# Context products in two pieces for three, and another set of first matmuls, in a two-layer graph attention kernel

## The chip, the cores and the metric

The kernel runs on the eight cores of one Trainium2 chip. Each core takes one of the eight batch entries and does the whole computation for it; the cores exchange nothing. The metric is the device time in microseconds of the slowest core.

## The reference, cut to what matters

Two layers of multi-head attention over 1024 nodes with 128 features, 4 heads of 32 features each. The first clips the scores and gives masked pairs the value -10, the second leaves masked pairs out. A residual and a layer norm follow each.

```python
# layer 1 (after layer 0, whose result is x)
q = (x @ wq.T + bq).reshape(b, n, H, HD).transpose(0, 2, 1, 3)
k = (x @ wk.T + bk).reshape(b, n, H, HD).transpose(0, 2, 1, 3)
v = (x @ wv.T + bv).reshape(b, n, H, HD).transpose(0, 2, 1, 3)
scores = jnp.einsum('bhnd,bhmd->bhnm', q, k) / jnp.sqrt(jnp.float32(HD))
scores = jnp.where(adj[None, None] == 0, -jnp.inf, scores)
attn = jnp.nan_to_num(jax.nn.softmax(scores, axis=-1), nan=0.0)
out = jnp.einsum('bhnm,bhmd->bhnd', attn, v)
out = out.transpose(0, 2, 1, 3).reshape(b, n, D_OUT)
return out @ wo.T + bo
...
x = _layernorm(x + _L1_gnn_ref(x, adj, ...), axis=-1)
```

## The kernel before, in words

The order of the work on each engine is written out by hand: one program per engine, with semaphores between them. TensorE executes its program in that order, and so do VectorE (DVE) and ScalarE (ACT).

**Start.** `zeros` is set by VectorE. TensorE then does eight matmuls on `zeros` (`WARM_UP`, line 477), whose result nobody reads, and waits for `a_in`, which brings weights and half of x. Then come the projections K0.0 and Q0.0 (line 323), which ScalarE and VectorE split into a high and a low part (`k_hi`, line 876, and `k_lo`, line 576), and matmuls that place each head in its stack (line 310). These need `place`, which VectorE makes (line 769) from the transfer `places`. A later projection, K0.1, goes through DRAM to fill the stack of keys for the scores from unit 8 on (line 384).

**Layer 0** works in 32 units (key tile, pair of heads); its sums and contexts are in line 406, where the four heads are four matmuls with 32 output columns each, side by side in the array.

**Layer 1** works in 32 units u = 4 qt + h: one tile of 128 queries and one head. For each unit:

- `score1` (line 423), TensorE: two matmuls of 512 columns into one of two halves of `score`. It waits until VectorE has taken unit u-2.
- `mask_max` (line 727), VectorE: adds the mask, takes the row maximum, writes to `stage`.
- `exp1` (line 932), ScalarE: exponential and row sum, in `stage`.
- `turn` (line 436), TensorE: eight 128x128 transposes, four into bank 0 and four into bank 1 of `small`. The first four wait for exp1(u) and for the copy of bank 0 of unit u-1, the other four for the copy of bank 1.
- `copy_turned`: bank 0 by ScalarE (line 942), bank 1 by VectorE (line 737), except for units with u mod 4 = 3, of which ScalarE copies both banks. They go to `ring`, which holds 8 units.
- `mix` (line 458), TensorE: the context product. For each of 8 key tiles and 4 heads a matmul of 128 rows by 32 columns on 128 query columns; each is two passes in the trace, since the data are fp32. `mix(qt)` needs all four units of its query tile and signals `l1_mixed` at its end, which frees four slots of `ring`.

TensorE's loop counts steps s. A step holds score1(s), turn(s-3) and perhaps a piece of mix. The steps are named here by s mod 4: step A (0), B (1), C (2) and D (3). The turn in step C is that of a unit whose two banks ScalarE copies. Before, mix was cut into pieces of 3, 2 and 3 key tiles (24, 16 and 24 passes) in A, B and C; D has none.

ScalarE's order in layer 1 is exp1(s), copy_turned(s-1, bank 0), and where s mod 4 = 0 also copy_turned(s-1, bank 1). VectorE's is mask_max(s), one conversion of the mask where s mod 4 = 2, copy_turned(s-2). In between stand `turn_inverse` R0 (line 471, step 20) and `project_out` O1.0 (line 356, step 25) on TensorE, `norm_context` (line 752) and `add_residual` (line 650) on VectorE.

Of the kernel before, what the change touches and what calls it, by code (L numbers as in the profile page):

```python
# [12 lines left out]
F32 = mybir.dt.float32  # L13
F32R = mybir.dt.float32r
BF16 = mybir.dt.bfloat16
# [5 lines left out]
P = 128  # L21
N = 1024
HALF = N // 2
T = N // P
HT = T // 2
HEADS = 4
HD = P // HEADS
RING = 8
STAGE = 4
UNITS = 32  # L30
# [11 lines left out]
Q_SCALE = (-SCALE / (2 * CLIP), SCALE)  # L42
EXP_SCALE0 = -2 * CLIP
DMA = 16
WARM_UP = 8
WARM_FILL = 4


# [18 lines left out]
WORK = 3  # L67
# [24 lines left out]
def taken_by(name):  # L92

    n = FILL_AT[name]
    return sum(e == FILLS[n][2] for _, _, e in FILLS[:n + 1])
# [13 lines left out]
def build(nc):  # L109
# [19 lines left out]
    with ExitStack() as ctx:  # L129
        def sb(name, shape, dt=F32):  # L130
            return ctx.enter_context(nc.sbuf_tensor(name, shape, dt))
# [30 lines left out]
        ident = sb("ident", [P, P])  # L162
        ones = sb("ones", [P, HD])
        eps_col = sb("eps_col", [P, 1])
        zeros = sb("zeros", [P, HALF], BF16)
        row_max = sb("row_max", [P, UNITS])
        row_sum = sb("row_sum", [P, UNITS])
        inv_sum = sb("inv_sum", [P, UNITS])
# [19 lines left out]
        score = ctx.enter_context(nc.psum_tensor("score", [P, 2, N], F32))  # L188
        small = ctx.enter_context(nc.psum_tensor("small", [P, 4, HALF], F32))

        def bank(b):
            if b < LAST:
                return small[:, b, :]
            return score[:, (b - LAST) // 2, (b - LAST) % 2 * HALF:((b - LAST) % 2 + 1) * HALF]
# [99 lines left out]
        def _(pe):  # L294
# [47 lines left out]
            def project_out(layer, part):  # L342
                name = f"O{layer}.{part}"
                bank_free(name)
                tiles = tiles_of(layer, part)
                half = tiles[0] // HT


                pe.wait_ge(l0_added if layer == 0 else l1_normed, part + 1 if layer else 7 + 5 * half)
                terms = [ctx_t[:, half, :]]  # L350
                if layer == 0 and half:
                    pe.wait_ge(l0_scaled, PAIRS - 1)
                    terms.append(scaled[:, 0, :])
                for t in range(tiles[0] % HT, tiles[0] % HT + tiles[1] - tiles[0]):
                    for i, context in enumerate(terms):
                        mm = pe.matmul(bank_of(name)[:, t * P:(t + 1) * P], context[:, t * P:(t + 1) * P], w_t[f"O{layer}"],  # L356
                                       start=(i == 0), stop=(i == len(terms) - 1))
                mm.then_inc(filled, 1)
# [10 lines left out]
            def score0(u):  # L369
                if u >= 2:  # L370

                    pe.wait_ge(l0_clipped, u - 1)
                half, kt, hp = u // 16, u // 2 % 8, u % 2
                if half == 0 and kt == 0:

                    pe.wait_ge(taken["act"], taken_by("SK0.0h3" if hp else "SQ0.0h1"))
                    pe.wait_ge(taken["dve"], taken_by("SQ0.0h3" if hp else "SQ0.0h0"))
                if u == 8:
                    pe.wait_ge(stacked["K0.1"], 4 * DMA)
                if u == 16:  # L380
                    pe.wait_ge(stacked["Q0.1"], 4 * DMA)
                for i in range(2):
                    h = 2 * hp + i
                    mm = pe.matmul(score[:, u % 2, i * HALF:(i + 1) * HALF], k_stack[:, h, kt * P:(kt + 1) * P],  # L384
                                   q_stack[:, h, half * HALF:(half + 1) * HALF], start=True, stop=True)
                mm.then_inc(l0_scored, 1)

            def pair(p):

                pe.wait_ge(l0_exped, 2 * p + 2)  # L390
                kt = p % T
                if p == 0:

                    pe.wait_ge(taken["dve"], taken_by("Q0.1"))
                for what in range(2):
                    b = (2 * p + what) % 3
                    if what == 0 and p >= 2:

                        pe.wait_ge(l0_scaled, p - 1)
                    if what == 1 and p >= 1:  # L400

                        pe.wait_ge(l0_logged, p)
                    for h in range(HEADS):
                        u = 2 * p + h // 2
                        weights = v_tok[0][:, kt, HD * h:HD * (h + 1)] if what else ones[:, :]
                        mm = pe.matmul(small[HD * h:HD * (h + 1), b, :], weights,  # L406
                                       ring[:, u % RING, (h % 2) * HALF:(h % 2 + 1) * HALF], start=True, stop=True)
                    mm.then_inc(l0_mixed if what else l0_summed, 1)

            def score1(u):  # L410

                if u >= 2:
                    pe.wait_ge(l1_masked, u - 1)
                else:
                    pe.wait_ge(l0_clipped, UNITS - 1 + u)
                qt, h = u // HEADS, u % HEADS
                if u < HEADS:

                    pe.wait_ge(taken["dve"], taken_by(f"K1.1h{h}"))
                if u == GROUP:  # L420
                    pe.wait_ge(stacked["Q1.1"], 4 * DMA)
                for i in range(2):
                    mm = pe.matmul(score[:, u % 2, i * HALF:(i + 1) * HALF], q_stack[:, h, qt * P:(qt + 1) * P],  # L423
                                   k_stack[:, h, i * HALF:(i + 1) * HALF], start=True, stop=True)
                mm.then_inc(l1_scored, 1)
# [11 lines left out]
                                          stage[:, u % STAGE, (HT * c + t) * P:(HT * c + t + 1) * P], ident[:, :])  # L437
                    mm.then_inc(l1_turned, 1)

            def mix(qt, part):  # L440

                if part == 0:
                    for copied in l1_copied:
                        copied_units = HEADS * (qt + 1)
                        pe.wait_ge(copied, copied_units)
                    if qt == 0:

                        pe.wait_ge(taken["dve"], taken_by("K1.1h3"))
                    if qt == HT:

                        pe.wait_ge(l1_normed, 1)
                    if qt == T - 1:

                        pe.wait_ge(l1_masked, UNITS)
                target = bank(2 if qt < T - 1 else LAST)
                for kt in ((0, 1, 2), (3, 4), (5, 6, 7))[part]:
                    for h in range(HEADS):
                        mm = pe.matmul(target[HD * h:HD * (h + 1), (qt % HT) * P:(qt % HT + 1) * P],  # L458
                                       v_tok[1][:, kt, HD * h:HD * (h + 1)],
                                       ring[:, (HEADS * qt + h) % RING, kt * P:(kt + 1) * P],  # L460
                                       start=(kt == 0), stop=(kt == T - 1))
                if part == 2:
                    mm.then_inc(l1_mixed, 1)

            def turn_inverse(group):
# [8 lines left out]

            pe.wait_ge(zeros_made, 1)
            for _ in range(WARM_UP):
                pe.matmul(score[:, 0, 0:HALF], zeros[:, 0:P], zeros[:, :], start=True, stop=True)
            pe.wait_ge(a_loaded, DMA)
            project("K0.0")
            pe.wait_ge(q_scaled, 1)  # L480
# [23 lines left out]
            for s in range(2, UNITS + 4):  # L504
                if s < UNITS:
                    score0(s)
                if s in (3, 4):

                    pe.wait_ge(taken["dve"], taken_by("V0.1"))
                    for _ in range(WARM_FILL):  # L510
                        pe.matmul(small[:, WORK, :], zeros[:, 0:P], zeros[:, :], start=True, stop=True)
                if s % 2 and s >= 5:
                    pair((s - 5) // 2)
                if s == 22:
                    project_out(0, 0)
# [27 lines left out]
            for s in range(UNITS + 3):  # L543
                if s < UNITS:
                    score1(s)
                if s < 2:
                    project_head(f"K1.1h{s + 2}")
                if s == 2:
                    project("Q1.1")
                if 3 <= s < UNITS + 3:  # L550
                    turn(s - 3)
                if 8 <= s < UNITS - 1 and s % 4 < 3:
                    mix(s // 4 - 2, s % 4)
                if UNITS <= s < UNITS + 2:
                    mix(T - 2, s - UNITS)
                if s == 20:
                    turn_inverse(0)
                if s == 25:
                    project_out(1, 0)

            turn_inverse(1)
            mix(T - 2, 2)
            mix(T - 1, 0)
            project_out(1, 1)
            mix(T - 1, 1)
            turn_inverse(2)
            mix(T - 1, 2)
            project_out(1, 2)

        @block.vector  # L570
# [601 lines left out]
```

## Time and profile before

The median of three runs is 182.69 us (182.19 to 187.38). The profiled execution took 182.04 us, of which the slowest core's span is 180.1 us (core 2; the others 178.7 to 179.8 us).

| part of the page | value |
|---|---|
| profiled execution, span of the slowest core | 182.04 us, 180.1 us |
| PE busy | 156.6 us (87%), 1317 instructions |
| DVE busy | 142.4 us (79%) |
| ACT busy | 127.9 us (71%) |
| POOL busy | 41.5 us (23%) |
| context products of layer 1 (L458) | 448 pass records, 16.6 us busy |
| transposes of layer 1 (L436) | 256, 34.1 us busy |
| HBM | 90 GB/s over the span |

PE is TensorE's matmuls, PEld its weight loads, which overlap them. A row of the timeline merges instructions of one line that follow each other; its first number is the start of the first one. A matmul's recorded time is longer than the distance to the next, since matmuls are pipelined; so costs on TensorE are read below from start to start. "[0.29 <-DVE row_max L727]" says how long the engine stood idle before, and what released it.

### The profile page before, as it was taken

To read this page: it belongs to the slowest core of one execution; us is meant where nothing else is said; L and a number is where in the kernel's file an instruction comes from. 1 tells how busy PE (TensorE), PEld (TensorE's weight loads), DVE (VectorE), ACT (ScalarE), POOL (GpSimd) and SP (SyncE) were. 2 spreads that over 40 slices of the span, in tenths; PEclk is the share of its full clock that TensorE was granted. 3 is DMA by queue.
4 is the path that set the end of the run, shared out by engine and by line. 5 is a ranking of instruction groups with operands and counts; after the bars stand their busy time and mean duration, and the time that the engine had idled before them with its cause. 6 is when DMAs were issued, how large, how long until landed. Compare 5 with 4: busy or idle time off the path is not lost.

```text
span 180.1 us, 3518 instructions; the slowest of 8 cores (178.7 to 180.1 us)
## 1 busy us (share of the span) xinstructions
PE 156.6 (87%) x1317; PEld 92.6 (51%) x1318; DVE 142.4 (79%) x264; ACT 127.9 (71%) x211; POOL 41.5 (23%) x44
## 2 busy tenths in 40 slices
PE   7799793999989979897759878999999999999980
PEld 2276331222324223174526355777778777767760
DVE  1669973699899999749973999978798879498664
ACT  2365684579887879956443588989898897889721
POOL 7100000225948279814420000000002000002400
PEclk9999999799999999999975999999999999999997
DMA  5999776893999000000000003900000000000022
GB/s 141 157 168 177 189 149 204 180 225 136 129 160 167 16 0 0 4 0 0 0 2 0 0 4 129 223 4 0 4 0 0 5 0 4 2 4 0 4 58 58
DMA packets 8592, 12.15 MB, mean 67 GB/s; under 512 B 512, under 2 KB 4736, under 8 KB 8576
## 3 DMA queue, kind: packets, MB, share of 16 engines
q1 hardware_dynamic: 5424, 7.74, 16.6%
q0 software_dynamic: 3152, 4.19, 16.1%
q8 instruction: 10, 0.16, 0.3%
q14 instruction: 6, 0.05, 0.1%
HBM read 14.03 MB, written 2.10 MB: 90 GB/s over the span
## 4 chain that ended last, share of the span: by engine, by line
PE 56%; DVE 18%; DMA 8%; issue 8%; ACT 7%; SPq 2%; DVEq 0%; ACTq 0%
PE small L436 12%; PE small L406 10%; PE score L423 8%; PE small L458 7%; PE score L384 6%; DVE stage L626 4%; DMA k_stack<-parts_K 3%; DMA x_t<-places 3%; PE small L356 3%; DMA parts_K<-k_lo 2%; PE small L310 2%; PE small L330 2%; PE small L320 2%; ACT ring L911 2%; DVE y L688 2%
## 5 line engine op out<-in xcount | busy, mean ns | idle before, releaser
L626 DVE SCALAR_TENSOR_TENSOR stage<-score,clip_mask 128x1024 f32<-128x1024 f32 x32 | 38.4, 1214 | 6.6 <-PE score L384 3.7
L727 DVE CUSTOM_DVE_ANT_0 stage<-score,bias_mask 128x1024 f32<-128x1024 f32 x32 | 38.6, 1215 | 1.4 <-PE score L423 1.4
L932 ACT ACTIVATE stage<-stage,row_max 128x1024 f32<-128x1024 f32 x32 | 36.8, 1150 | 3.7 <-DVE row_max L727 3.3
L911 ACT ACTIVATE ring<-stage 128x1024 f32<-128x1024 f32 x32 | 33.6, 1049 | 2.4 <-DVE stage L626 2.4
L436 PE MATMUL small<-ident,stage 128*128 128x128 f32 x256 | 34.1, 275 | 1.1 <-ACT ring L942 0.6
L436 PEld LDWEIGHTS small<-ident,stage 128*128 128x128 f32 x256 | 28.9, 140 | 7.7 <-issue 3.0
L384 PE MATMUL score<-q_stack,k_stack 128*128 128x512 f32 x64 | 22.2, 446 | 6.9 <-DVE stage L626 3.9
L942 ACT ACTIVATE ring<-small 128x512 f32<-128x512 f32 x39 | 22.5, 594 | 5.9 <-PE small L436 5.2
L423 PE MATMUL score<-k_stack,q_stack 128*128 128x512 f32 x64 | 23.8, 453 | 2.8 <-DVE row_max L727 1.4
L1043 POOL TENSOR_TENSOR ctx_t<-ctx_t,scaled 128x512 f32<-128x512 f32 x12 | 15.4, 1285 | 43.8 <-DVE scaled L641 41.7
L737 DVE COPY ring<-small 128x512 f32<-128x512 f32 x25 | 17.2, 689 | 10.1 <-PE small L436 10.1
L384 PEld LDWEIGHTS score<-q_stack,k_stack 128*128 128x128 f32 x64 | 10.1, 188 | 23.2 <-issue 11.9
L1094 POOL TENSOR_TENSOR norm_row<-inv_sum,ones 128x512 f32<-128x512 f32 (+2 forms) x3 | 2.3, 756 | 71.0 <-DVE inv_sum L745 71.0
L406 PE MATMUL small<-ring,ones 128*32 128x512 f32 x128 | 17.9, 633 | 0.8 <-ACT ring L911 0.4
L406 PE MATMUL small<-ring,v_tok 128*32 128x512 f32 x128 | 17.2, 609 | 0.0
L458 PE MATMUL small<-ring,v_tok 128*32 128x128 f32 x448 | 16.6, 277 | 0.0
L919 ACT ACTIVATE norm_row<-small 128x512 f32<-128x512 f32 x16 | 9.5, 596 | 9.8 <-PE small L406 9.7
L423 PEld LDWEIGHTS score<-k_stack,q_stack 128*128 128x128 f32 x64 | 9.9, 193 | 8.9 <-issue 4.6
L458 PEld LDWEIGHTS small<-ring,v_tok 128*32 128x32 f32 x448 | 11.0, 109 | 3.6 <-issue 3.6
L641 DVE TENSOR_TENSOR scaled<-small,norm_row 128x512 f32<-128x512 f32 x14 | 9.5, 682 | 2.5 <-ACT norm_row L923 2.4
L923 ACT ACTIVATE norm_row<-norm_row 128x512 f32<-128x512 f32 x16 | 9.9, 622 | 0.1
L406 PEld LDWEIGHTS small<-ring,v_tok 128*32 128x32 f32 x128 | 4.3, 114 | 10.2 <-issue 9.9
(116 smaller groups left out, 182.7 us busy)
## 6 DMA issues: line engine op xcount, KB each, us to landing
q_stack<-parts_Q SPq DMA_DIRECT2D x8, 256.0 KB, 4.6
bias_mask<-adj POOLq DMA_DIRECT2D x1, 2048.0 KB, 18.8
clip_mask<-adj_t POOLq DMA_DIRECT2D x1, 1024.0 KB, 16.9
k_stack<-parts_K SPq DMA_DIRECT2D x4, 256.0 KB, 4.8
c_in<-pack_c SPq DMA_DIRECT2D x1, 834.0 KB, 11.5
clip_mask<-adj_t POOLq DMA_DIRECT2D x2, 256.0 KB, 9.5
clip_mask<-adj_t POOLq DMA_DIRECT2D x1, 512.0 KB, 11.8
parts_Q<-q_hi SPq DMA_DIRECT2D x2, 256.0 KB, 3.6
```

Of the source, the lines that this page charges most:

```text
L384: mm = pe.matmul(score[:, u % 2, i * HALF:(i + 1) * HALF], k_stack[:, h, kt * P:(kt + 1) * P], q_stack[:, h, half * HALF:(half + 1) * HALF ...
L406: mm = pe.matmul(small[HD * h:HD * (h + 1), b, :], weights, ring[:, u % RING, (h % 2) * HALF:(h % 2 + 1) * HALF], start=True, stop=True)
L423: mm = pe.matmul(score[:, u % 2, i * HALF:(i + 1) * HALF], q_stack[:, h, qt * P:(qt + 1) * P], k_stack[:, h, i * HALF:(i + 1) * HALF], sta ...
L436: mm = pe.transpose(small[:, c, t * P:(t + 1) * P], stage[:, u % STAGE, (HT * c + t) * P:(HT * c + t + 1) * P], ident[:, :])
L458: mm = pe.matmul(target[HD * h:HD * (h + 1), (qt % HT) * P:(qt % HT + 1) * P], v_tok[1][:, kt, HD * h:HD * (h + 1)], ring[:, (HEADS * qt + ...
L626: dve.scalar_tensor_tensor(out=stage[:, u % STAGE, :].rearrange("p (h n) -> p h n", h=2), in0=score[:, u % 2, :].rearrange("p (h n) -> p h ...
L727: dve.tensor_tensor_reduce(out=stage[:, u % STAGE, :], in0=score[:, u % 2, :], in1=bias_mask[:, u // HEADS, :], scale=-1.0, scalar=3e38, o ...
L737: dve.tensor_copy(ring[:, u % RING, HALF:N], small[:, 1, :]).then_inc(l1_copied[1], 1)
L911: act.activation(ring[:, u % RING, :], stage[:, u % STAGE, :], ACT.Exp, scale=EXP_SCALE0)\
L932: act.activation(stage[:, u % STAGE, :], stage[:, u % STAGE, :], ACT.Exp, bias=row_max[:, u:u + 1], scale=-1.0, accum_out=row_sum[:, u:u + ...
L942: act.activation(ring[:, u % RING, c * HALF:(c + 1) * HALF], small[:, c, :], ACT.Copy)\
L1043: pool.tensor_tensor(ctx_t[:, half, :], ctx_t[:, half, :], scaled[:, p % 2, :], ALU.add)\
```

## The change: what it does

Three things. In layer 1 each context product but the last is cut into two pieces of four key tiles (32 passes each), in steps A and B; C and D have none. The product of query tile 6 thereby ends before turn(31) and no longer after turn_inverse R1. The last product keeps its three pieces. At the start, four of the eight matmuls on `zeros` (bf16, 128x512) are replaced by eight fp32 matmuls that each use 32 rows of the array and write all 128 partitions of one of four banks, two for each bank; `zeros` is twice as wide for it.

```diff
-WARM_UP = 8
+WARM_UP = 4
...
-        zeros = sb("zeros", [P, HALF], BF16)
+        zeros = sb("zeros", [P, N], BF16)
...
-            def mix(qt, part):
+            def mix(qt, kts):
 
-                if part == 0:
+                if kts[0] == 0:
...
-                for kt in ((0, 1, 2), (3, 4), (5, 6, 7))[part]:
+                for kt in kts:
...
-                if part == 2:
+                if kts[-1] == T - 1:
                     mm.then_inc(l1_mixed, 1)
...
             for _ in range(WARM_UP):
-                pe.matmul(score[:, 0, 0:HALF], zeros[:, 0:P], zeros[:, :], start=True, stop=True)
+                pe.matmul(score[:, 0, 0:HALF], zeros[:, 0:P], zeros[:, 0:HALF], start=True, stop=True)
+            for _ in range(2):
+                for h in range(HEADS):
+                    rows = zeros[HD * h:HD * (h + 1), :].bitcast(F32)
+                    pe.matmul(score[:, h // 2, h % 2 * HALF:(h % 2 + 1) * HALF], rows[:, 0:P], rows, start=True, stop=True)
...
-                if 8 <= s < UNITS - 1 and s % 4 < 3:
-                    mix(s // 4 - 2, s % 4)
-                if UNITS <= s < UNITS + 2:
-                    mix(T - 2, s - UNITS)
+                if 8 <= s <= UNITS and s % 4 == 0:
+                    mix(s // 4 - 2, range(0, HT))
+                if 8 <= s < UNITS + 2 and s % 4 == 1:
+                    mix(s // 4 - 2, range(HT, T))
...
             turn_inverse(1)
-            mix(T - 2, 2)
-            mix(T - 1, 0)
+            mix(T - 1, range(0, 3))
             project_out(1, 1)
-            mix(T - 1, 1)
+            mix(T - 1, range(3, 5))
             turn_inverse(2)
-            mix(T - 1, 2)
+            mix(T - 1, range(5, T))
             project_out(1, 2)
```

TensorE in layer 1, one round of four steps as it repeats (A, B, C, D), before; a row is line, operation, output, inputs and count of matmuls:

```order
L423 MATMUL score<-k_stack,q_stack 128x512 x2
L436 MATMUL small<-ident,stage 128x128 x8
L458 MATMUL small<-ring,v_tok 32x128 x12
L423 MATMUL score<-k_stack,q_stack 128x512 x2
L436 MATMUL small<-ident,stage 128x128 x8
L458 MATMUL small<-ring,v_tok 32x128 x8
L423 MATMUL score<-k_stack,q_stack 128x512 x2
L436 MATMUL small<-ident,stage 128x128 x8
L458 MATMUL small<-ring,v_tok 32x128 x12
L423 MATMUL score<-k_stack,q_stack 128x512 x2
L436 MATMUL small<-ident,stage 128x128 x8
```

Three of the four steps hold a piece of the context product. The same round now:

```order
L423 MATMUL score<-k_stack,q_stack 128x512 x2
L436 MATMUL small<-ident,stage 128x128 x8
L458 MATMUL small<-ring,v_tok 32x128 x16
L423 MATMUL score<-k_stack,q_stack 128x512 x2
L436 MATMUL small<-ident,stage 128x128 x8
L458 MATMUL small<-ring,v_tok 32x128 x16
L423 MATMUL score<-k_stack,q_stack 128x512 x2
L436 MATMUL small<-ident,stage 128x128 x8
L423 MATMUL score<-k_stack,q_stack 128x512 x2
L436 MATMUL small<-ident,stage 128x128 x8
```

Behind the turn of step C there is now no product, so the turn of step D and that of the next A follow sooner after it. The orders of ScalarE and VectorE are the same as before. TensorE's end, from the last product piece before the last two turns on, as one piece of the difference:

```order
 L423 MATMUL score<-k_stack,q_stack 128x512 x2
 L436 MATMUL small<-ident,stage 128x128 x16
-L458 MATMUL small<-ring,v_tok 32x128 x12
+L458 MATMUL small<-ring,v_tok 32x128 x16
 L436 MATMUL small<-ident,stage 128x128 x8
-L458 MATMUL small<-ring,v_tok 32x128 x8
+L458 MATMUL small<-ring,v_tok 32x128 x16
 L436 MATMUL small<-ident,stage 128x128 x8
 L471 MATMUL small<-ident,norm_row 128x128 x3
-L458 MATMUL small<-ring,v_tok 32x128 x12
 L458 MATMUL score<-ring,v_tok 32x128 x12
 L356 MATMUL small<-c_in,ctx_t 128x128 x3
```

The twelve matmuls that stood between R1 (line 471) and the last product are gone from there; eight of them now stand before turn(31), four before turn(30).

## Rows read from the trace of the kernel before

**Rows 1.** The page's part 4, the chain that ended last: shares by engine.
```profile
PE 56%; DVE 18%; DMA 8%; issue 8%; ACT 7%; SPq 2%; DVEq 0%; ACTq 0%
```

**Rows 2.** Timeline, PE, one round of layer 1: start us, us, engine, line, operation.
```profile
121.84 0.71 PE L423 MATMUL score<-k_stack,q_stack 128*128 128x512 f32 x2
...
125.77 0.64 PE L458 MATMUL small<-ring,v_tok 128*32 128x128 f32 x16
126.34 0.73 PE L423 MATMUL score<-k_stack,q_stack 128*128 128x512 f32 x2
126.91 1.03 PE L436 MATMUL small<-ident,stage 128*128 128x128 f32 x8
127.88 0.86 PE L458 MATMUL small<-ring,v_tok 128*32 128x128 f32 x24
128.67 0.73 PE L423 MATMUL score<-k_stack,q_stack 128*128 128x512 f32 x2
129.24 1.03 PE L436 MATMUL small<-ident,stage 128*128 128x128 f32 x8
130.03 0.71 PE L423 MATMUL score<-k_stack,q_stack 128*128 128x512 f32 x2
130.62 1.10 PE L436 MATMUL small<-ident,stage 128*128 128x128 f32 x8
```

**Rows 3.** Timeline, ACT, the same round from step C on.
```profile
127.55 1.09 ACT L942 ACTIVATE ring<-small 128x512 f32<-128x512 f32 x2 [0.38 <-PE small L436]
128.52 1.15 ACT L932 ACTIVATE stage<-stage,row_max 128x1024 f32<-128x1024 f32 x1
...
129.87 0.60 ACT L942 ACTIVATE ring<-small 128x512 f32<-128x512 f32 x1
130.37 1.14 ACT L932 ACTIVATE stage<-stage,row_max 128x1024 f32<-128x1024 f32 x1
...
131.50 0.59 ACT L942 ACTIVATE ring<-small 128x512 f32<-128x512 f32 x1
```

**Rows 4.** Timeline, PE, the steps of layer 1 where it waits.
```profile
149.58 0.73 PE L423 MATMUL score<-k_stack,q_stack 128*128 128x512 f32 x2 [0.18 <-DVE row_max L727]
...
159.03 0.73 PE L423 MATMUL score<-k_stack,q_stack 128*128 128x512 f32 x2 [0.29 <-DVE row_max L727]
...
165.41 1.10 PE L436 MATMUL small<-ident,stage 128*128 128x128 f32 x8 [0.34 <-ACT ring L942]
```

**Rows 5.** Timeline, PE, the turns of step 30 and of unit 31.
```profile
161.71 1.03 PE L436 MATMUL small<-ident,stage 128*128 128x128 f32 x8
...
169.43 1.06 PE L436 MATMUL small<-ident,stage 128*128 128x128 f32 x8
```

**Rows 6.** The page's part 5: the mask and maximum on VectorE.
```profile
L727 DVE CUSTOM_DVE_ANT_0 stage<-score,bias_mask 128x1024 f32<-128x1024 f32 x32 | 38.6, 1215 | 1.4 <-PE score L423 1.4
```

**Rows 7.** Timeline, all engines, the start.
```profile
0.87 0.27 DVE L755 MEMSET zeros<- 128x256 uint32 x1 [0.87 <-PEq L1143]
...
1.20 3.59 PE L477 MATMUL score<-zeros 128*128 128x512 bf16 x8 [1.20 <-DVE zeros L755]
...
4.59 2.96 PE L323 MATMUL small<-a_in 128*128 128x512 f32 x4
...
6.37 1.67 DVE L769 TENSOR_SCALAR place<-x_t,head_rows 128x512 fp32r<-128x512 f32 x4 [1.73 <-DMA x_t<-places]
6.60 0.69 ACT L876 ACTIVATE k_hi<-small,a_in 128x512 fp32r<-128x512 f32 x1 [4.57 <-PE small L323]
...
7.96 0.74 DVE L576 SCALAR_TENSOR_TENSOR k_lo<-small,a_in,k_hi 128x512 fp32r<-128x512 f32 x1
```

**Rows 8.** Timeline, PEld, weight loads of line 406 at the low clock.
```profile
31.36 0.20 PEld L406 LDWEIGHTS small<-ring,ones 128*32 128x32 f32 x8 [0.67 <-issue]
32.22 0.20 PEld L406 LDWEIGHTS small<-ring,v_tok 128*32 128x32 f32 x4 [0.66 <-issue]
```

**Rows 9.** That stretch: busy (x) of PE, PEld, DVE, ACT, POOL; granted clock, DMA share, GB/s.
```profile
30.00:34.00 4.00, 4.00 (x20) 1.21 (x20) 2.95 (x3) 0.63 (x2) 1.26 (x1) 0.58 0.48 112
```

More of the change, by code:

```diff
@@ L510, in _ @@
                     for _ in range(WARM_FILL):
-                        pe.matmul(small[:, WORK, :], zeros[:, 0:P], zeros[:, :], start=True, stop=True)
+                        pe.matmul(small[:, WORK, :], zeros[:, 0:P], zeros[:, 0:HALF], start=True, stop=True)
                 if s % 2 and s >= 5:
```

## The prediction

> **What bounds the kernel now.** I read the chain of waits first: 56% of the span's chain is TensorE [rows 1]. The timeline of TensorE then shows where. In layer 1 it runs back to back from about 115 us to the end, in rounds of four steps: 121.84 to 130.03, 8.19 us [rows 2]. A reader should take from these rows the distances from start to start, not the recorded lengths. Score to turn is 0.57 (126.34 to 126.91). A turn with no product behind it lasts 0.79 (129.24 to 130.03), one with a product 0.97 (126.91 to 127.88). A piece of 24 passes lasts 0.79 (127.88 to 128.67), one of 16 0.57 (125.77 to 126.34).
>
> Then I read ScalarE beside it, since a turn waits for the copy of the unit before [rows 3]. This shows what TensorE's own rows hide: ScalarE is only just in time. Its copy at 129.87 is followed by the turn at 130.62, 0.75 later. Later in the layer a turn does wait for such a copy [rows 4]. So I take 0.75 as the shortest way from the start of the copy to the next turn, and the turn at 130.62 as standing at that limit with nothing to spare. In two rounds VectorE holds up TensorE as well [rows 4].
>
> **The pieces in layer 1, TensorE alone.** 16 passes more or less are not proportional: 8 passes cost 0.79 - 0.57 = 0.22, 0.0275 each. A piece of 24 costs 0.79 plus the longer turn, 0.97 - 0.79 = 0.18; that is 0.97, of which 24 x 0.0275 = 0.66 are passes and 0.31 belong to the piece as such. A piece of 32 then costs 1.19. A round before: 4 x (0.57 + 0.79) + 2 x 0.97 + 0.75 = 8.13, and 0.06 more in the rows, which is the second half of the turn at 130.62 waiting for its bank. Now: 5.44 + 2 x 1.19 = 7.82. One piece fewer gives back 0.31 a round, if nothing else is late.
>
> The Trainium skill, TensorEngine Tiling (Array Packing), "Key Properties", says that a change of tiling mode drains TensorE; the 0.31 of a piece agrees with that. By this rule alone the change is a gain, and the sum would end 2.2 us under the time before.
>
> **What the gap in C was covering.** The product that stood in step C gave ScalarE its time. Behind the turn of step C ScalarE has, in its own order: the double copy, which starts 0.64 after the turn (126.91 to 127.55); an exponential 0.97 later (128.52); the single copy of step D's turn, at the soonest 1.13 after that (130.37 to 131.50 is such a pair without a gap); and 0.75 after this copy starts, the turn of the next step A may start [rows 2, 3]. Together 0.64 + 0.97 + 1.13 + 0.75 = 3.49 from the turn in C to the turn in A. TensorE's own way was 126.91 to 130.62, 3.71, so that was covered. Without a product in C it is 0.79 + 0.57 + 0.79 + 0.57 = 2.72. TensorE must wait 0.77 at the turn of step A. ScalarE's exponentials cannot be taken earlier, and the mask step they need is done well before: VectorE's round is four of 1.2 [rows 6], three copies and a mask, under 7 of some 8.6.
>
> A round is now 3.49 + 2 x (0.97 + 1.01 + 0.57) = 8.59, where 1.01 is the piece of 32 from its start to the next score. Against 8.19 each round **loses 0.40**.
>
> **Sum over layer 1.** Counted from step 8, always between the turns of steps C.
> - Steps 8 and 9 to the turn of step 10: 64 passes instead of 40 stand before it in the same two pieces, 24 x 0.0275: +0.67.
> - Three rounds (steps 10 to 22, the third with R0 in both): +0.40 each, +1.20.
> - Rounds 22 to 26 and 26 to 30: before, VectorE held up TensorE there by 0.18 and 0.29 of plain idle time in the rows [rows 4], some 0.36 with what it pushed. TensorE now comes later to these scores, since it has already waited for ScalarE; the 0.40 shrinks to 0.04 each: +0.08. What is late next here is again ScalarE.
> - From the turn of step 30 to turn(31): before, from 161.71 to 169.43 [rows 5], 7.72. Now 3.49 + 2 x (0.97 + 1.01) = 7.45: -0.27. Between the two the second half of turn(30) waited for a bank that VectorE copied late; the longer pieces cover that wait.
> - Behind turn(31): the 24 passes of tile 6 after R1 are gone, but the last product still waits for the copy of unit 31, so of 0.8 I count 0.15: -0.15.
>
> Sum: 0.67 + 1.20 + 0.08 - 0.27 - 0.15 = **+1.5 us**. `l1_mixed` comes one step earlier than before; ScalarE and VectorE did not wait for it in the rows, so it gives nothing. If a piece costs 0.16 less or 0.1 more than I read, the sum moves between +1.2 and +1.9, since the wait for ScalarE stays what it is.
>
> **The start.** Before, eight matmuls start at 1.20 and end ahead of K0.0 at 4.59, about 0.43 each [rows 7]. The memset of twice the width takes 0.2 to 0.27 longer [rows 7], so four of them end near 3.1. The new eight are fp32, two passes each: 16 passes. No row has a matmul on 32 rows of the array; the nearest is line 406, 32 columns, four side by side. There four tiles' first passes and four tiles' second passes start 0.86 apart (31.36 to 32.22) [rows 8], at a granted clock of 0.58 in that stretch, thus mostly at 1.2 GHz [rows 9]. Bounds: side by side, 4 x 0.86 = 3.4; one after the other, 16 x 0.86 = 13.8 at 1.2 GHz, about 8.4 when the clock rises 3 us on the way (K0.0's four passes lie within 2.96 us, less than 3.4, so it rose during them). Below zero: K0.0 cannot start before its data, so no gain. I take the lower one, since the code gives each row group its own bank as line 406 gives each its own columns. TensorE is then free at about 6.4 instead of 4.59, but at 2.4 GHz by then: K0.0 is out by 7.3, k_hi is made from 7.3 to 8.0 instead of from 6.60. The work that needs it, k_lo, starts at 7.96, behind `place`, which waits for the transfer of `places` [rows 7]. The delay is hidden but for 0.1: **+0.1**. If that cover is gone, as on a core whose transfer lands a microsecond sooner, it costs up to 0.6 there, on a core that is not the last.
>
> The Trainium skill, TensorE: Matmul & The Clock Gate, "Measured speedup vs the span model", has four row tiles at 3.07 times one; an estimate from it is 16 x 0.86 / 3.07 = 4.5 instead of 3.4, and the start would cost some 0.6 more. No row here shows row tiles.
>
> **Rivals.**
> 1. *TensorE alone counts (faster).* ScalarE catches up, and each of seven tiles gives back 0.31: -2.2, 180.2 us. For it: TensorE's rows show almost no idle time. Against it: the copy at 129.87 is at its limit already, and ScalarE has a double copy at just the place where the cover is taken. It decides if the way from turn to turn behind step C were under 2.72 instead of 3.49. Chance 0.12. The page on tiling named above speaks for this one.
> 2. *The start is longer.* The row tiles run half side by side, or the clock rises later: K0.0 some 2 us later than its cover; with the 1.5 of layer 1 about 186. Nothing in the trace excludes it. Chance 0.10.
> 3. *The row tiles run one after the other.* K0.0 at about 11.5 instead of 6.4, 5 us on the path through K0.1 and the stack of keys: 188.8. Chance 0.06.
> 4. *Nothing moves.* The waits of ScalarE and VectorE share out so that gain and loss cancel: 182.4. Chance 0.06.
>
> **How the numbers follow.** The sum is against the profiled execution, 182.04 (span 180.1, the rest lies around it): 182.04 + 1.5 + 0.1 = 183.6. The median shown is 0.65 above that execution, the two lower runs 0.4 on average; with half of that, **183.9 us**. Chance 0.66, with a range of its own from 183.0 to 185.0. For 8 in 10 I leave out rival 1 and rival 3: 182.0 to 186.5. A measurement here can tell about 2% from no change: below 179.0 or above 186.3. Faster by that only if rival 1 is larger than worked out: 0.02. Slower: rival 3 and a third of rival 2: 0.10. Within: 0.88.
>
> **What would show it.** In the timeline after: rounds of 8.6; an idle time near 0.7 before the turn of each step A, released by ScalarE's copy (line 942); two pieces of 32 passes with 1.0 from start to next score; no idle time for VectorE at steps 25 and 29; turn(30) without a wait in its middle. At the start: line 481's 16 passes in four groups 0.86 apart, and k_lo at about 8.0. Rounds of 7.8 with no idle time would make it wrong on the side of rival 1; a k_lo past 9 on the side of rivals 2 and 3. Idle time before the turn but rounds of 8.2 or less would mean that the piece's own cost was read too small.

## The result, and the profile after

The changed kernel takes 184.28 us (median of 6 runs, 183.9 to 185.0), the kernel before 182.72 us (6 runs). The ratio is 1.0109, 95% interval 1.0078 to 1.014: slower by about 2 us, clear of no change, though within the 2% that count as the same. In some executions the cores of one die run longer at a lower granted clock: the ratios leave these out (the runs of before at 187 us are such), and the execution profiled below is a mild one, with medians of 179.5 and 181.5 us for its two dies, but the same time for layer 1 on all eight cores.

The page of the profile after, parts 1 and 4:

```profile
span 182.2 us, 3542 instructions; the slowest of 8 cores (178.8 to 182.2 us)
...
PE 156.5 (86%) x1329; PEld 92.6 (51%) x1330; DVE 143.2 (79%) x264; ACT 127.0 (70%) x211; POOL 41.4 (23%) x44
...
PE 54%; DVE 15%; ACT 13%; issue 10%; DMA 5%; SPq 1%; ACTq 0%; DVEq 0%
```

The profiled execution took 184.1 us. TensorE is no busier than before, and the chain holds nearly twice the share of ScalarE, 13% where it was 7% [rows 1].

The timeline of TensorE on that core, one round from the turn of step C to the next (columns as in [rows 2]):

```profile
128.46 1.04 PE L436 MATMUL small<-ident,stage 128*128 128x128 f32 x8
129.25 0.71 PE L423 MATMUL score<-k_stack,q_stack 128*128 128x512 f32 x2
129.84 1.06 PE L436 MATMUL small<-ident,stage 128*128 128x128 f32 x8
130.66 0.71 PE L423 MATMUL score<-k_stack,q_stack 128*128 128x512 f32 x2
131.94 1.06 PE L436 MATMUL small<-ident,stage 128*128 128x128 f32 x8 [0.56 <-ACT ring L945]
132.94 1.08 PE L458 MATMUL small<-ring,v_tok 128*32 128x128 f32 x32
133.95 0.73 PE L423 MATMUL score<-k_stack,q_stack 128*128 128x512 f32 x2
...
137.06 1.03 PE L436 MATMUL small<-ident,stage 128*128 128x128 f32 x8
```

The round is 137.06 - 128.46 = 8.60 us, where it was 8.19 [rows 2]. Score to turn was 0.57; at step A it is now 131.94 - 130.66 = 1.28. The row calls only 0.56 of this idle, since the recorded length of the score's matmuls runs on into it; read from start to start the wait is 0.71. ScalarE beside it (in this build its copy is line 945 and its exponential line 935):

```profile
129.10 1.09 ACT L945 ACTIVATE ring<-small 128x512 f32<-128x512 f32 x2 [0.82 <-PE small L436]
130.07 1.15 ACT L935 ACTIVATE stage<-stage,row_max 128x1024 f32<-128x1024 f32 x1
...
131.20 0.59 ACT L945 ACTIVATE ring<-small 128x512 f32<-128x512 f32 x1
131.68 1.16 ACT L935 ACTIVATE stage<-stage,row_max 128x1024 f32<-128x1024 f32 x1
```

Two things are to be seen. From the double copy on ScalarE has no gap: 129.10, 130.07, 131.20. And it stood idle for 0.82 just ahead of the double copy, waiting for TensorE. So within one round each engine waits for the other, and neither is busy all the time. TensorE's view of waits adds this up over the whole kernel (engine and line, waited for: us in total, times, longest):

```profile
PE small L436 <- ACT ring L945: 4.1, 7, 1.0
```

Seven waits: one for each of the steps A from step 8 on, the last and longest of them at turn(29).

The end of layer 1, from turn(29) on:

```profile
167.62 1.06 PE L436 MATMUL small<-ident,stage 128*128 128x128 f32 x8 [1.03 <-ACT ring L945]
...
169.63 1.09 PE L436 MATMUL small<-ident,stage 128*128 128x128 f32 x8
...
171.66 1.09 PE L436 MATMUL small<-ident,stage 128*128 128x128 f32 x8
...
177.45 0.46 PE L356 MATMUL score<-c_in,ctx_t 128*128 128x128 f32 x2 [0.51 <-DVE ctx_t L755]
```

Turn(30), at 169.63, has no gap in its middle any more, while turn(31) comes 2.03 behind it. From there to the last matmul it is 5.79.

The start:

```profile
0.92 0.48 DVE L758 MEMSET zeros<- 128x512 uint32 x1 [0.92 <-PEq L1146]
1.46 1.89 PE L477 MATMUL score<-zeros 128*128 128x512 bf16 x4 [1.46 <-DVE zeros L758]
3.28 0.52 PEld L481 LDWEIGHTS score<-zeros 32*128 32x128 f32 x8 [0.84 <-issue]
4.30 0.35 PEld L481 LDWEIGHTS score<-zeros 32*128 32x128 f32 x4 [0.50 <-issue]
5.15 0.35 PEld L481 LDWEIGHTS score<-zeros 32*128 32x128 f32 x4 [0.50 <-issue]
5.17 1.67 DVE L772 TENSOR_SCALAR place<-x_t,head_rows 128x512 fp32r<-128x512 f32 x4 [0.93 <-DMA x_t<-places]
7.01 2.12 PE L323 MATMUL small<-a_in 128*128 128x512 f32 x4
8.38 0.69 ACT L879 ACTIVATE k_hi<-small,a_in 128x512 fp32r<-128x512 f32 x1 [6.35 <-PE small L323]
9.10 0.75 DVE L579 SCALAR_TENSOR_TENSOR k_lo<-small,a_in,k_hi 128x512 fp32r<-128x512 f32 x1 [2.26 <-ACT k_hi L879]
```

A row tile is one of the new matmuls on 32 rows of the array. They do run side by side: four at a time, 0.85 apart (4.30 to 5.15). But on this core K0.0 starts at 7.01, and VectorE waits 2.26 for k_hi, where before it went on from `place` to k_lo without a wait [rows 7].

### The profile page after: what moved, and what is told of

It is laid out like the page before. It is cut to its first block, busy times and chain, and to the rows that moved or that the text cites. A ratio compares the mean times of both kernels' runs of the same rounds, so it can differ in the third digit from the quotient of the medians.

```text
span 182.2 us, 3542 instructions; the slowest of 8 cores (178.8 to 182.2 us)
## 1 busy us (share of the span) xinstructions
PE 156.5 (86%) x1329; PEld 92.6 (51%) x1330; DVE 143.2 (79%) x264; ACT 127.0 (70%) x211; POOL 41.4 (23%) x44
## 4 chain that ended last, share of the span: by engine, by line
PE 54%; DVE 15%; ACT 13%; issue 10%; DMA 5%; SPq 1%; ACTq 0%; DVEq 0%
PE small L406 10%; PE small L436 10%; PE small L458 8%; PE score L384 6%; PE score L423 5%; ACT ring L945 4%; DMA k_stack<-parts_K 4%; DVE stage L629 4%; ACT stage L935 3%; PE small L356 3%; PE small L310 2%; PE small L330 2%; PE score L481 2%; PE small L320 2%; ACT ring L914 2%
## 5 line engine op out<-in xcount | busy, mean ns | idle before, releaser
L458 PE MATMUL small<-ring,v_tok 128*32 128x128 f32 x448 | 15.1, 276 | 0.0
L458 PEld LDWEIGHTS small<-ring,v_tok 128*32 128x32 f32 x448 | 11.4, 109 | 2.4 <-issue 2.4
L879 ACT ACTIVATE k_hi<-small,a_in 128x512 fp32r<-128x512 f32 x3 | 2.1, 687 | 10.9 <-PE small L323 10.9
```

## The experiments

"Layer 1" below is the time from the start of the first context product of layer 1 to the start of the last two matmuls of all. It was the same within 0.04 us on all eight cores of each kernel: 60.2 before, 61.7 in the changed kernel. The other marks are starts in us, means over the eight cores of one profiled execution; k_lo is VectorE's first one.

| kernel | ratio to before, 95% interval | layer 1 | K0.0 starts | k_lo | K0.1 | first score that needs the K stack |
|---|---|---|---|---|---|---|
| before | 1 | 60.2 | 4.58 | 7.27 | 15.59 | 29.69 |
| changed | 1.0109 (1.0078 to 1.014) | 61.7 | 6.37 | 8.36 | 16.15 | 29.99 |
| e1, pieces alone | 1.0105 (1.0077 to 1.0134) | 61.7 | 4.59 | 7.36 | 15.95 | 29.65 |
| e2, start alone | 1.0059 (1.0029 to 1.009) | 60.2 | 6.53 | 8.57 | 16.53 | 30.74 |
| e3, pieces in A and C | 0.994 (0.9917 to 0.9963) | 59.0 | 4.58 | 7.14 | 15.53 | 29.92 |
| e4, short second copy | one run, 182.25 us | 59.4 | 4.57 | 7.22 | 16.24 | 29.39 |
| e5, four pieces | one run, 185.63 us | 62.5 | 4.57 | 7.16 | 15.49 | 29.89 |
| e6, A and C, double copy moved | 0.9925 (0.9896 to 0.9954) | 58.0 | 4.59 | 7.41 | 15.37 | 30.04 |
| e7, four at the start | 1.0004 (0.9981 to 1.0026) | 60.2 | 4.24 | 7.31 | 15.74 | 30.18 |
| e8, twelve at the start | 0.9993 (0.9968 to 1.0018) | 60.2 | 5.96 | 7.94 | 15.63 | 29.75 |
| e9, changed again | 1.0087 (1.0055 to 1.0119) | 61.7 | 6.64 | 8.71 | 16.14 | 30.21 |
| e10, start alone again | 1.0022 (1.0001 to 1.0043) | 60.2 | 6.56 | 8.50 | 16.13 | 30.29 |
| e11, one set of row tiles | 1.0004 (0.9984 to 1.0024) | 60.2 | 5.21 | 7.55 | 15.87 | 30.32 |

**The two parts of the change, each alone.** The first two kernels are the kernel before with one part of the change each. e1 has `mix` as in the changed kernel and this at the start:

```diff
-WARM_UP = 4
+WARM_UP = 8
...
-            for _ in range(2):
-                for h in range(HEADS):
-                    rows = zeros[HD * h:HD * (h + 1), :].bitcast(F32)
-                    pe.matmul(score[:, h // 2, h % 2 * HALF:(h % 2 + 1) * HALF], rows[:, 0:P], rows, start=True, stop=True)
```

> The two pieces alone, with the eight bf16 matmuls of before at the start. Theory (ScalarE's chain behind step C): rounds of 8.60 us, a wait for ScalarE's copy at each step A, and 1.55 us more than before from the first product to the last matmul (61.7 for 60.2); the whole 1.5 over before, ratio 1.008, and at most 0.3 under the changed kernel. Rival (the start makes the loss): ratio 1.002 or less. Rival (a piece of 32 passes costs more than its passes): rounds of 8.6, but with no idle time before the turn of step A.

Measured 1.0105, layer 1 at 61.7 on every core, 1.5 over before. The pieces alone make nearly all of the loss, with the wait for ScalarE. The rival by which the start makes the loss falls.

e2 is the kernel before with the changed start and its own `mix`.

> The other matmuls at the start alone, layer 1 as before. Theory: k_lo starts some 0.9 us later, but most of it is covered by transfers, so 0 to 0.4 us over before, ratio 1.000 to 1.002; first product to last matmul 60.2 as before. Rival (the start makes the loss): ratio 1.008.

Measured 1.0059, more than I expected, with layer 1 at 60.2. By this figure the start is not free. Its interval and those of e1 and of the changed kernel do not add up neatly (1.0105 and 1.0059 against 1.0109), so both it and the changed kernel were run again, beside each other.

> The changed kernel again, beside the other two of this group on one chip. Theory (layer 1 costs 1.55, the start some 0.5 through a K0.0 that is 1.9 us late): 2.0 us over before, ratio 1.009 to 1.013. Rival (the start costs nothing): ratio 1.008.

Measured 1.0087 (1.0055 to 1.0119), a little under my range; its interval reaches into it. Neither this nor the 1.0109 lies clear of the 1.0105 of the pieces alone: on top of the pieces no cost of the start can be told in the times.

> The other matmuls at the start alone, again. Theory: ratio 1.002 to 1.006, K0.1 0.5 to 0.9 us later than before. Rival (the first figure, 1.006, was chance): ratio within 1.000 and 1.002.

Measured 1.0022, in the range for a cost, but its interval begins at 1.0001, so the rival is not excluded by the time alone. The marks say more: over the 32 cores of the four executions with the changed start, k_lo starts at 8.54, K0.1 at 16.24 and the first score that needs the stack of keys at 30.31; over the 48 cores of before, e1, e3, e4, e5 and e6, with the old start, at 7.26, 15.70 and 29.76. So 1.3 us at k_lo are 0.5 at K0.1 and still 0.5 when the stack is there.

How much of that reaches the end is not shown. At the first context product of layer 1 the same two groups stand at 114.74 and 114.53, with a standard error of 0.2 each: no difference that can be told. And single executions scatter at the stack of keys as widely as the groups differ there. With the old start they lie between 29.39 and 30.04, with the changed start between 29.99 and 30.74, and e7 and e11 below stand at 30.18 and 30.32 and take the time of the kernel before.

**Is it the gap behind step C?** e3 keeps two pieces of 32 passes and moves the second from step B to step C:

```diff
-                if 8 <= s < UNITS + 2 and s % 4 == 1:
+                if (8 <= s < UNITS and s % 4 == 2) or s == UNITS + 1:
                     mix(s // 4 - 2, range(HT, T))
```

> Two pieces of four key tiles as in the changed kernel, but in steps A and C, with the start of before. Theory: the piece in step C covers ScalarE's double copy, exponential and copy again; the way from the turn in C to the turn in A is 0.97 + 1.01 + 0.57 + 0.79 + 0.57 = 3.91, over 3.49; rounds of 7.9 to 8.0, no long wait for ScalarE at step A, VectorE waits left at steps 25 and 29; 1.1 us under before, ratio 0.994. Rival (two long pieces cost by themselves): rounds of 8.6 as in the changed kernel, ratio 1.008. Rival (VectorE becomes the bound once TensorE is faster): rounds of 8.2 or more with waits for the row maximum.

Measured 0.994: the number of pieces is the same as in the changed kernel, and it is faster than before. Its timeline, TensorE on the slowest core, one round from step D on:

```profile
122.04 0.71 PE L423 MATMUL score<-k_stack,q_stack 128*128 128x512 f32 x2
122.62 1.10 PE L436 MATMUL small<-ident,stage 128*128 128x128 f32 x8
123.65 1.08 PE L458 MATMUL small<-ring,v_tok 128*32 128x128 f32 x32
...
127.64 1.08 PE L458 MATMUL small<-ring,v_tok 128*32 128x128 f32 x32
...
130.01 0.71 PE L423 MATMUL score<-k_stack,q_stack 128*128 128x512 f32 x2
```

A round is 130.01 - 122.04 = 7.97 us, and no row of it names ScalarE. So taking one piece away does shorten the round, by 0.22 (8.19 to 7.97), where two turns without a product do not follow each other at the double copy. That is less than the 0.31 of the sum for TensorE alone.

**Is it ScalarE's chain?** e4 is e1 with less work in the second copy alone. Of bank 1 of the units with u mod 4 = 3 (but for unit 31, whose bank 1 VectorE copies) it takes 32 of 512 columns; the rest of these values is left out, and the result of the kernel is not the right one:

```diff
+                width = HD if c else HALF
-                act.activation(ring[:, u % RING, c * HALF:(c + 1) * HALF], small[:, c, :], ACT.Copy)\
+                act.activation(ring[:, u % RING, c * HALF:c * HALF + width], small[:, c, 0:width], ACT.Copy)\
```

> The mix-only kernel, in which ScalarE's second copy (bank 1 of the units with u mod 4 = 3) takes 32 columns instead of 512, so that part of the values in the ring is left out of the computation. Theory: the chain behind step C gets shorter by what that copy gets shorter, from 0.49 to some 0.2 start to start; the wait before the turn of step A shrinks by 0.3 and rounds are 8.3 instead of 8.6. Rival (the wait is for something else than this chain): rounds stay at 8.6.

ScalarE and TensorE on one core, from the double copy on:

```profile
126.62 0.69 ACT L942 ACTIVATE ring<-small 128x512 f32<-128x512 f32 x2 [0.82 <-PE small L436]
127.20 1.15 ACT L931 ACTIVATE stage<-stage,row_max 128x1024 f32<-128x1024 f32 x1
...
128.33 0.60 ACT L942 ACTIVATE ring<-small 128x512 f32<-128x512 f32 x1
```

```profile
120.86 1.06 PE L436 MATMUL small<-ident,stage 128*128 128x128 f32 x8 [0.17 <-ACT ring L942]
...
129.07 1.06 PE L436 MATMUL small<-ident,stage 128*128 128x128 f32 x8 [0.18 <-ACT ring L942]
```

Double copy to exponential is 0.58 instead of 0.97 (129.10 to 130.07 in the changed kernel), 0.39 less. The round is 129.07 - 120.86 = 8.21 instead of 8.60, 0.39 less. I had put the short copy at 0.2 and it took 0.1; what it saved went one to one into the round, and TensorE's wait at step A fell from 0.56 to 0.18 in the rows. TensorE's order was not touched, so the wait is this chain.

**Does a piece have a cost of its own?** e5 has the same passes in four pieces of two key tiles, one of them between score and turn of step C:

```diff
+                if 8 <= s < UNITS and s % 4 == 2:
+                    mix(s // 4 - 2, range(4, 6))
                 if 3 <= s < UNITS + 3:
                     turn(s - 3)
```

(with `range(0, 2)` in A, `range(2, 4)` in B and `range(6, T)` behind the turn of C).

> The mix-only kernel with four pieces of two key tiles for each context product: in A and B behind the turn, in C one ahead of the turn and one behind it. The passes are the same, 64 a round. Theory (each piece costs 0.31 of its own, whatever its length): 5.44 + 64 x 0.0275 + 4 x 0.31 = 8.44 a round, no wait for ScalarE over 0.1 (the piece behind the turn of C covers it), thus 0.25 more a round than before and 0.16 less than the changed kernel. Rival (only the change between rounds with and without pieces costs, not the piece): rounds of 8.2 as before.

```profile
129.22 0.71 PE L423 MATMUL score<-k_stack,q_stack 128*128 128x512 f32 x2
...
133.51 0.73 PE L423 MATMUL score<-k_stack,q_stack 128*128 128x512 f32 x2
134.18 0.65 PE L458 MATMUL small<-ring,v_tok 128*32 128x128 f32 x16
134.75 1.09 PE L436 MATMUL small<-ident,stage 128*128 128x128 f32 x8
135.78 0.64 PE L458 MATMUL small<-ring,v_tok 128*32 128x128 f32 x16
...
137.71 0.71 PE L423 MATMUL score<-k_stack,q_stack 128*128 128x512 f32 x2
```

The round is 137.71 - 129.22 = 8.49 us, 0.30 over before with one piece more. The piece costs something of its own even where score and turn, both with whole-array matmuls, stand on either side of it: from score to turn it is now 134.75 - 133.51 = 1.24 instead of 0.57, and 16 passes of 0.0275 are 0.44 of that, which leaves 0.23. So the fourth piece adds 0.30 to a round, while taking the third away gave back 0.22: a piece's own cost is 0.2 to 0.3 us here and depends on its neighbours. The Trainium skill, TensorEngine Tiling (Array Packing), "Key Properties", says that a change of tiling mode drains TensorE. The trace agrees in so far as each piece costs something beyond its passes; that this cost is a drain, no run here shows.

Layer 1 as a whole takes 62.5 in e5, longer than in the changed kernel (61.7), although this round is 0.11 shorter. The difference comes later: in steps 25 and 29 TensorE waits for VectorE again, 0.40 and 0.51 in the rows on the slowest core, which it does not in the changed kernel.

**More of the same?** e6 is e3 with the double copy at another unit of four, eight of them instead of seven:

```diff
-            return g % 4 != 3 or g == UNITS - 1
+            return g % 4 != 0 or g == UNITS - 1
```

> The pieces in steps A and C with the start of before, and ScalarE's double copy moved from the units with u mod 4 = 3 to those with u mod 4 = 0. Theory: rounds stay near 8.0, since TensorE sets them, but VectorE, which held up TensorE near steps 25 and 29, has its heavy steps spread otherwise: 0 to 0.7 us under the kernel with the pieces in A and C, ratio to before 0.990 to 0.994. Rival (VectorE holds up TensorE elsewhere instead): ratio over 0.994.

Measured 0.9925. Layer 1 from its first product on is 1.0 shorter than in e3 (58.0 against 59.0), but that product itself starts 1.0 later on average over the cores (115.5 against 114.5), and the intervals of the two ratios overlap. Whether it is the better of the two stays open. Both are faster than the kernel before and the changed one.

**The start.** e7 and e8 are the kernel before with `WARM_UP = 4` and `WARM_UP = 12` instead of 8.

> The kernel before with four bf16 matmuls at the start instead of eight and nothing in their place. Theory: K0.0 waits for its data as before and starts by 4.6; if the clock rises no later than before, the same time, ratio 1.000 within 0.002. Rival (fewer matmuls let the clock rise later): K0.0 and Q0.0 take up to 3.4 us and the matmuls behind them run at 1.2 GHz, 1 to 2 us more, ratio 1.005 to 1.01.

Measured 1.0004. K0.0 starts with its data, at 4.24, and K0.1 is at 15.74: four of the eight matmuls could go with nothing in their place. But the first half of the rival came true. K0.0 and Q0.0 together, on the slowest core:

```profile
4.39 3.78 PE L323 MATMUL small<-a_in 128*128 128x512 f32 x4 [1.31 <-DMA a_in<-pack_a]
```

They take 3.67 to 3.78 on the eight cores, where before it was 1.88 to 2.96 [rows 7 has the 2.96], and their weight loads are 0.86 apart, the distance at the low clock [rows 8]. The profile's granted clock reads 1.00 there, so it is from this distance that I infer that TensorE came to the full clock later. What fell is the price that the rival put on it: q_lo is 0.9 late (8.84 on average for 7.95), but the first score only 0.2 (12.04 for 11.88), and the time does not move.

> The kernel before with twelve bf16 matmuls at the start, which keep TensorE until some 6.0 to 6.3 us, about as long as the changed start does, with no row tiles. Theory (what the start costs is that K0.0 comes late): k_lo starts about 1 us later than before, K0.1 about 0.5, ratio 1.002 to 1.006 like the other matmuls alone. Rival (the row tiles or the wider memset do it): no difference to before, ratio 1.000.

Measured 0.9993. K0.0 starts 1.4 us late and k_lo 0.7, and K0.1 does not move. I had expected a small loss. So a k_lo at 7.94 is covered as far as the interval (0.9968 to 1.0018) can tell.

e11 has `for _ in range(1)` around the row tiles.

> The kernel before with four bf16 matmuls and four instead of eight of the row-tiled ones (8 passes). Theory (what costs is how late K0.0 comes): TensorE is free at about 5.0, K0.0 is 0.5 us late, covered by the transfers, ratio 0.999 to 1.001. Rival (row tiles or the wider memset cost by themselves, or keep the clock low): ratio 1.003 or more.

Measured 1.0004, k_lo at 7.55, K0.1 at 15.87. One set of row tiles and the wider memset cost nothing that can be told by themselves. If the changed start has a cost, the cover ends between a k_lo at 7.94 (e8) and one at 8.4 to 8.7; the intervals of e8 and e10 overlap, so this limit is not shown.

## Why the prediction was right, and where a step missed

Predicted 183.9 us, measured 184.28; ratio 1.0109; the 1.6 us of the sum over 182.04 would be 1.009. The likeliest case came in: rounds that lose 0.40 to a wait for ScalarE. Step by step, from the turns of steps C on the slowest core (119.86, 128.46, 137.06, 146.05, 155.54, 164.14 after; 118.72, 126.91, 135.11, 143.70, 153.15, 161.71 before):

| term | predicted | measured |
|---|---|---|
| round, and what it loses | 8.59, +0.40 | 8.60, +0.41, +0.40, +0.40 |
| turn in C to turn in A | 3.49 | 3.48 |
| wait at step A | 0.77 | 0.71 |
| two rounds in which VectorE had held up TensorE | +0.04 each | +0.04 each |
| piece of 32 passes to next score | 1.01 | 1.01 |
| steps 8 and 9 | +0.67 | +0.64 |
| step 30 to turn(31) | -0.27 (7.45) | -0.20 (7.52) |
| behind turn(31) | -0.15 | -0.20 |
| layer 1 in all | +1.5 | +1.5 |
| the start | +0.1 | +0.5 at the stack of keys, +0.2 with an error of 0.3 at the first product of layer 1 |

- The reading of ScalarE's copy at 129.87 and the turn at 130.62 [rows 2, 3] as a limit, in a round that showed almost no idle time, carried the result. e4 and e3 show that it was the cause and not just a sum that fits. The wait came out at 0.71 and not 0.77, since TensorE's own way from the turn in C to that in A is 131.94 - 128.46 - 0.71 = 2.77 and not 2.72; the round does not hang on that.
- VectorE's waits near steps 25 and 29 [rows 4] are gone, as foretold: their place is taken by the wait for ScalarE.
- **A piece's own cost was read too large.** "One piece fewer gives back 0.31 a round": in e3, in whose round nothing waits for ScalarE, it gave back 0.22, and layer 1 became 1.2 shorter (60.2 to 59.0), not 2.2. In the changed kernel this did not show, since ScalarE's chain sets the round there.
- Rival 1, TensorE alone, was real as a mechanism, as e3 shows. It fell because of where the gap was put.
- Rival 3, row tiles one after the other, fell: 0.85 between groups of four. The Trainium skill, TensorE: Matmul & The Clock Gate, "Measured speedup vs the span model", has four row tiles at 3.07 times one. Here 16 passes took 7.01 - 3.28 = 3.73 on the slowest core, where 16 x 0.86 = 13.8 would be one after the other: 3.7 times. So the measured time lies between the 3.4 of the sum and the 4.5 of the estimate from that figure.
- **The delay at the start was sized too small.** The step missed by which TensorE is free at about 6.4, K0.0 is out by 7.3, k_hi is made from 7.3 on and the delay is hidden behind a k_lo at 7.96 but for 0.1. TensorE was free at 6.37 on average, but at 5.80 to 7.01 on the single cores. The bf16 matmuls ended at 3.28 and not near 3.1 and the first group took 1.02 and not 0.86; the next groups are 0.85 apart on the slowest core (4.30 to 5.15), the distance that line 406 had at the low clock [rows 8], while on other cores they come closer together on the way. The profile's granted clock reads 1.00 throughout this stretch, so the level is an inference from these distances. From K0.0 to k_hi it is 1.2 to 1.4 where I took 0.9. k_lo came at 8.36 on average, and 0.5 us are left of it at the stack of keys. I had looked at one core, the slowest, whose transfer of `places` happened to be late (k_lo at 7.96, for 7.27 on average); on the others the cover is smaller, and any of them can become the slowest.
- Rival 2 had this direction. Its sign, a k_lo past 9, did show on the slowest core (9.10), but the delay left at the stack of keys is a quarter of its 2 us.

That the total came so close is partly chance. The runs of before that count in the ratio have a median of 182.44; 1.6 over that is 184.0, and the 0.2 to the measured 184.28 are less than the scatter of the runs. So the total neither confirms nor refutes the start's +0.1. In layer 1 the small misses cancel as well: +0.64 for +0.67, -0.20 for -0.27, -0.20 for -0.15.

What stays open: the cost of the start (1.0059 and 1.0022 over before, nothing that can be told on top of the pieces), what the own cost of a piece is made of, and why e6 gains in layer 1 and starts it later.

## What to carry to other kernels

An engine that is busy all the time can still be exactly as fast as its partner allows: before taking work out of it, walk the partner's chain from start to start at each place where the work would go missing, and look for a wait that is now zero. A batching that saves its overhead should be spaced so that each dependent pair of steps still has cover between them; the same two pieces were 1% slower in neighbouring steps and 0.6% faster in alternate ones. And read the cover of a start-up delay on all cores, not on the one that was slowest once.

## What was not expected of the hardware

A piece of the context product costs 0.23 us beyond its passes even between two whole-array operations, and a fourth piece makes the round 0.30 longer, as much as 11 passes of 0.0275. At the start, twelve instead of eight matmuls on zeros, or four, moved the time by nothing that could be measured (0.9993 and 1.0004). With four of them TensorE comes to the full clock later, as I infer from the distances of its passes (0.86), and that too is not seen in the time: q_lo is 0.9 late and the first score only 0.2.
